# Numerical features in two row halves of the array, taken in turn by even and odd output tiles

**Trace summary.** The page is one execution under the profiler, slowest core; times in us unless marked ns, Lnnn a source line. Parts: engine busy times, 40 slices in busy tenths (PEclk is TensorE's granted clock), DMA queues, the critical chain, the costliest instruction groups (busy, mean ns, idle before and its releaser), DMA issues.

```text
span 649.7 us, 8446 instructions
## 1 busy us (share of the span) xinstructions
PE 598.2 (92%) x3200; PEld 541.6 (83%) x3200; DVE 248.6 (38%) x419; ACT 259.0 (40%) x370; POOL 407.8 (63%) x423
## 2 busy tenths in 40 slices
PE   0195999989599999999999999999999999999997
PEld 0195999989599999999999888888887888888884
DVE  6344678412251432525263143162243234050214
ACT  4022456343253543346364223262335232361324
POOL 6777777777777777777777777777777770000000
PEclk9998999999799999999999999999999999999999
DMA  7658889898678885988887476766665576555500
GB/s 249 250 146 298 253 304 327 286 341 269 183 244 281 276 270 152 309 281 273 291 284 220 145 233 219 227 219 221 221 219 156 161 225 200 188 193 193 195 29 1
DMA packets 53126, 146.74 MB, mean 226 GB/s; under 512 B 10923, under 2 KB 11701, under 8 KB 53086
## 3 DMA queue, kind: packets, MB, share of 16 engines
q1 hardware_dynamic: 39764, 132.54, 58.8%
q0 software_dynamic: 13312, 13.66, 10.8%
q10 hardware_dynamic: 10, 0.01, 0.0%
HBM read 133.05 MB, written 13.12 MB: 225 GB/s over the span
## 4 chain that ended last, share of the span: by engine, by line
PE 72%; POOL 19%; issue 6%; DMA 1%; DVE 1%; ACT 0%; SPq 0%; DVEq 0%
PE bank L514 22%; PE bank L515 22%; PE bank L516 22%; POOL rows L229 19%; PE bank L525 2%; PE bank L524 2%; PE bank L530 1%; DMA rows<-emb,idx 1%; PE bank L544 1%; PE bank L528 0%; DMA par<-params 0%; DVE x_l L406 0%; DVE turned L400 0%; ACT x_h L264 0%; PE bank L615 0%
## 5 line engine op out<-in xcount | busy, mean ns | idle before, releaser
L229 POOL DMA_INDIRECT rows<-emb,idx x416 | 406.1, 976 | 129.0 <-issue 126.5
L243 ACT CAST w_h<-w_in 128x1024 fp32r<-128x1024 f32 x125 | 128.9, 1048 | 220.3 <-PE bank L516 103.9
L514 PE MATMUL bank<-x_h,w_h 128*128 128x384 f32 (+2 forms) x520 | 183.2, 352 | 16.9 <-DVE x_l L406 16.9
L515 PE MATMUL bank<-x_l,w_h 128*128 128x384 f32 (+2 forms) x520 | 182.3, 351 | 0.0
L516 PE MATMUL bank<-x_h,w_l 128*128 128x384 f32 (+2 forms) x520 | 182.2, 350 | 0.0
L514 PEld LDWEIGHTS bank<-x_h,w_h 128*128 128x128 f32 x520 | 100.6, 193 | 26.2 <-DVE x_l L406 18.1
L514 PE MATMUL bank<-even_h,w_h 128*128 128x384 f32 (+2 forms) x310 | 107.4, 347 | 0.1
L515 PEld LDWEIGHTS bank<-x_l,w_h 128*128 128x128 f32 x520 | 100.7, 194 | 8.1
L516 PEld LDWEIGHTS bank<-x_h,w_l 128*128 128x128 f32 x520 | 100.5, 193 | 8.1
L516 PE MATMUL bank<-even_h,w_l 128*128 128x384 f32 (+2 forms) x310 | 107.2, 346 | 0.0
L515 PE MATMUL bank<-even_l,w_h 128*128 128x384 f32 (+2 forms) x310 | 107.2, 346 | 0.0
(11 more groups left out here) (68 smaller groups left out, 462.6 us busy)
## 6 DMA issues: line engine op xcount, KB each, us to landing
w_l<-lo_kept SPq DMA_DIRECT2D x100, 512.0 KB, 3.9
w_in<-w0e SPq DMA_DIRECT2D x65, 512.0 KB, 6.6
w_in<-w SPq DMA_DIRECT2D x60, 512.0 KB, 5.1
lo_kept<-w_l SPq DMA_DIRECT2D x25, 512.0 KB, 6.4
rows<-emb,idx POOLq DMA_INDIRECT x416
h_f<-w SPq DMA_DIRECT2D x1, 512.0 KB, 5.1
h_f<-w0n SPq DMA_DIRECT2D x1, 308.0 KB
cat_in<-cat SPq DMA_DIRECT2D x1, 208.0 KB, 2.5
```

The lines of the kernel that those rows point to most:

```text
L229: pool.indirect_dma_start(rows[q][:, c, :], None, emb, bass.IndirectOffsetOnAxis(ap=idx[:, at:at + 1], axis=0)).then_inc(rows_here[q], 16)
L243: nc.scalar.copy(w_h[:, s, :], w_in[:, s, :]).then_inc(w_hi, 1)
L514: nc.tensor.matmul(dst, wh[:, cols], xh, start=False, stop=False)
L515: nc.tensor.matmul(dst, wh[:, cols], xl, start=False, stop=False)
```

**Timings so far.**

| what | value |
|---|---|
| time, median of 3 | 647.89 us |
| profiled execution, its own time | 651.5 us |
| its span | 649.7 us |
| PE busy | 598.2 us (92%) |
| PE weight loads busy | 541.6 us (83%) |
| GpSimd busy | 407.8 us (63%) |
| VectorE busy | 248.6 us (38%) |
| ScalarE busy | 259.0 us (40%) |
| mean granted TensorE clock | 0.988 |

**Task.**

```python
x = concat([numerical_features, emb_flat], axis=1)       # 2048 x (13 + 26*64)
linear_out = relu(x @ w_wide + b_wide)
h = x
for w, b in ((w0, b0), (w1, b1), (w2, b2), (w3, b3)):    # widths 1024, 1024, 512, 256
    h = relu(h @ w + b)
return sigmoid(h @ w4 + b4 + linear_out)                 # w4: 256 x 1
```

**Patch.** The features and their weights stand in partitions 0 to 44 and once more in 64 to 108. A copy holds three blocks of 13 rows, at 0, 13 and 32 of it. The host writes the same values to all of them; VectorE multiplies by a column of ones and zeros and subtracts the rounded product, which leaves the low part where the column is one and the value, rounded, where it is zero. The matmul of an even output tile reads partitions 0 to 44 and that of an odd one 64 to 108. The memsets and ScalarE's two copies for the features and their weights are gone.

```diff
+HALF = P // 2
+ROWS = BLK + NUM
+NROWS = HALF + ROWS
...
-        num_in = sb("num_in", [BLK + NUM, UNIT])
-        num_x = sb("num_x", [P, UNIT], F32R)
-        num_w = sb("num_w", [P, D0], F32R)
+        num_in = sb("num_in", [NROWS, UNIT])
+        num_x = sb("num_x", [NROWS, UNIT], F32R)
+        num_m = sb("num_m", [NROWS, UNIT], F32R)
+        num_w = sb("num_w", [NROWS, D0], F32R)
...
-            pool.memset(raw(num_w[:]), 0.0)
-            pool.memset(raw(num_x[:]), 0.0).then_inc(const_set, 1)
...
-            def split_num(u, n):
-                act.wait_ge(num_here, 16 * (u + 1))
-                nc.scalar.copy(num_x[0:BLK + NUM, 0:n], num_in[:, 0:n]).then_inc(num_hi, 1)
...
-            nc.scalar.copy(num_w[0:2 * BLK + NUM, :], wn_in).then_inc(fixed_hi, 1)
...
             def split_num(u, n):
-                dve.wait_ge(num_hi, u + 1)
+                dve.wait_ge(num_here, 16 * (u + 1))
+                nc.vector.tensor_scalar(num_m[:, 0:n], num_in[:, 0:n], par[0:NROWS, COL_MX:COL_MX + 1], None, ALU.mult).then_inc(num_hi, 1)
                 dve.wait_ge(wide_added, ADDS * u + 2)
...
-                nc.vector.tensor_tensor(num_x[2 * BLK:2 * BLK + NUM, 0:n], num_in[0:NUM, 0:n], raw(num_x[0:NUM, 0:n]),
-                                        ALU.subtract).then_inc(num_split, 1)
+                dve.wait_ge(num_hi, u + 1)
+                nc.vector.tensor_tensor(num_x[:, 0:n], num_in[:, 0:n], raw(num_m[:, 0:n]), ALU.subtract).then_inc(num_split, 1)
...
+            dve.wait_ge(wn_here, 16)
+            nc.vector.tensor_scalar(wn_m, wn_in, par[0:NROWS, COL_MW:COL_MW + 1], None, ALU.mult).then_inc(wn_hi, 1)
+            dve.wait_ge(wn_hi, 1)
+            nc.vector.tensor_tensor(num_w[:], wn_in, raw(wn_m), ALU.subtract).then_inc(fixed_lo, 1)
...
-            nc.vector.tensor_tensor(num_w[BLK:BLK + NUM, :], wn_in[0:NUM, :], raw(num_w[0:NUM, :]), ALU.subtract).then_inc(fixed_lo, 1)
...
             def numerical(u, n, m):
 
-                nc.tensor.matmul(bank[m][:, 0:n], num_w[:, m * P:(m + 1) * P], num_x[:, 0:n], start=True, stop=False)
+                rows_of = slice(m % 2 * HALF, m % 2 * HALF + ROWS)
+                nc.tensor.matmul(bank[m][:, 0:n], num_w[rows_of, m * P:(m + 1) * P], num_x[rows_of, 0:n], start=True, stop=False)
```

More of the change, by code:

```diff
@@ L36 @@
 COL_AT = COL_B4 + 1
-COLS = COL_AT + 2 * Q
+COL_MX, COL_MW = COL_AT + 2 * Q, COL_AT + 2 * Q + 1
+COLS = COL_MW + 1
+HALF = P // 2
+ROWS = BLK + NUM
+NROWS = HALF + ROWS
 def before(u, size):
@@ L130, in build @@
         x_hi, x_split = sem("x_hi"), sem("x_split")
-        num_hi, num_split = sem("num_hi"), sem("num_split")
+        num_hi, num_split, wn_hi = sem("num_hi"), sem("num_split"), sem("wn_hi")
         wide_added, wide_hi, wide_split = sem("wide_added"), sem("wide_hi"), sem("wide_split")
@@ L170, in raw @@
             return ap.bitcast(F32)
-        wn_in = h_f[0:2 * BLK + NUM, 0:2, :].rearrange("p s n -> p (s n)")
+        wn_m = even_h[0:NROWS, 0:2, :].rearrange("p s n -> p (s n)")
+        wn_in = h_f[0:NROWS, 0:2, :].rearrange("p s n -> p (s n)")
         w3_in = h_f[:, 2:4, :].rearrange("p s n -> p (s n)").rearrange("p (k n) -> p k n", k=M2)
@@ L293, in start_unit @@
                 split_x(u, n, 0)
-                split_num(u, n)
             def unit(u, n, n_next):
@@ L335, in _ @@
             nc.scalar.copy(w3_h[:], w3_in).then_inc(fixed_hi, 1)
-            act.wait_ge(wn_here, 16)
-            act.wait_ge(const_set, 2)
-            nc.scalar.copy(num_w[0:2 * BLK + NUM, :], wn_in).then_inc(fixed_hi, 1)
             act.wait_ge(params_here, 16)
@@ L489, in _ @@
             nc.vector.tensor_tensor(w3_l[:], w3_in, raw(w3_h[:]), ALU.subtract).then_inc(fixed_lo, 1)
+            dve.wait_ge(wn_here, 16)
+            nc.vector.tensor_scalar(wn_m, wn_in, par[0:NROWS, COL_MW:COL_MW + 1], None, ALU.mult).then_inc(wn_hi, 1)
+            dve.wait_ge(wn_hi, 1)
+            nc.vector.tensor_tensor(num_w[:], wn_in, raw(wn_m), ALU.subtract).then_inc(fixed_lo, 1)
             dve.wait_ge(fixed_hi, 2)
-            nc.vector.tensor_tensor(num_w[BLK:BLK + NUM, :], wn_in[0:NUM, :], raw(num_w[0:NUM, :]), ALU.subtract).then_inc(fixed_lo, 1)
-            dve.wait_ge(fixed_hi, 3)
             nc.vector.tensor_tensor(w4_l[:], par[:, COL_W4:COL_W4 + M3], raw(w4_h[:]), ALU.subtract).then_inc(fixed_lo, 1)
@@ L641, in _ @@
             pe.wait_ge(fixed_lo, 3)
-            pe.wait_ge(const_set, 2)
+            pe.wait_ge(const_set, 1)
             pe.wait_ge(x_split, 2)
@@ L660, in tiles, with stacked, ones_at @@
         return np.concatenate([full, last])
-    def stacked(a, times):
-        out = np.zeros((BLK * (times - 1) + NUM, a.shape[1]), a.dtype)
-        for g in range(times):
-            out[BLK * g:BLK * g + NUM] = a
+    def stacked(a):
+        out = np.zeros((NROWS, a.shape[1]), a.dtype)
+        for at in (0, NUM, BLK, HALF, HALF + NUM, HALF + BLK):
+            out[at:at + NUM] = a
+        return out
+    def ones_at(at):
+        out = np.zeros((P, 1), np.float32)
+        for r in (at, HALF + at):
+            out[r:r + NUM] = 1
         return out
@@ L679 @@
         np.broadcast_to(np.asarray(L0_rec_b_wide), (P, 1)), np.broadcast_to(np.asarray(L0_rec_b4), (P, 1)),
-        first_row.astype(np.float32), (first_row + VOCAB - 1).astype(np.float32)], axis=1)
+        first_row.astype(np.float32), (first_row + VOCAB - 1).astype(np.float32), ones_at(0), ones_at(NUM)], axis=1)
     cat = np.asarray(r_cat_features)
@@ L685 @@
     arrays = {
-        "num_t": stacked(np.asarray(r_numerical_features).T, 2), "cat": np.concatenate([cat_full, cat_last], axis=1),
+        "num_t": stacked(np.asarray(r_numerical_features).T), "cat": np.concatenate([cat_full, cat_last], axis=1),
         "emb": np.asarray(L0_rec_emb_tables).reshape(TABLES * VOCAB, EMB),
-        "w0e": tiles(w0), "w0n": stacked(w0[:NUM], 3), "w1": np.asarray(L0_rec_w1), "w2": np.asarray(L0_rec_w2),
+        "w0e": tiles(w0), "w0n": stacked(w0[:NUM]), "w1": np.asarray(L0_rec_w1), "w2": np.asarray(L0_rec_w2),
         "w3": np.asarray(L0_rec_w3), "params": params,
```

**Predicted.** GpSimd's indirect DMAs were taken to bound the kernel until about 171 us, then TensorE's matmuls. From 647.9 us, 1.9 saved and 2.2 added gave 648.2 us, no measurable difference, within 645.8 to 651.2.

**Effect.** The edit cost 3.9% of the run time.

The changed kernel took 674.64 us (median; 672.8 to 674.94), and the kernel before took 648.48 us beside it. The ratio is 1.0386, with a 95% interval of 1.036 to 1.0412: 3.9% slower, where no measurable difference was predicted.

The account below looks back on a forecast made before the run.

Parts of the forecast that it names:

- TensorE's part: Numerical matmuls of the three later units: side-by-side running saves 1.9 us, changes of height add 2.2 us, up to 2.9.
- larger feature and weight loads at the start: Opening: these loads were to end well before the first matmul at 30.0 us, so no time was added for them.
- the loads of the later units: Feature loads issued in later units: the prediction did not mention them and gave them no time.
- VectorE's new work: One more multiply per unit, estimated at 0.4 to 0.7 us; VectorE has slack there, so nothing was added.
- six changes: Each later unit, between half-height and full-height matmuls: at most 0.16 us each, 18 changes up to 2.9 us, about three quarters taken.
- three turns of 0.23 us saved: Each later unit: eight matmul turns become five, saving three turns at 0.17, 0.23 and 0.23 us, 1.9 us in all.
- the gathers as the bound of the first two units: Until about 171 us GpSimd's indirect DMAs set the time, so TensorE's savings in the first two units are waited away.
- TensorE's stream as the bound behind them: From about 171 us TensorE's matmuls set the time, with the numerical matmuls directly on the chain in three later units.

**Why the prediction was wrong.**

The prediction was 648.2 us, no difference, and it named only TensorE's part as uncertain. The kernel took 674.6 us beside 648.5.

**The main cause: the loads of the features and of their weights, 109 rows each, run on one DMA engine.** The prediction said that larger feature and weight loads at the start end well before the first matmul at 30.0 us, and gave the loads of the later units no term at all. That step failed. With nothing changed in the kernel before but the rows loaded, 109 instead of 45 (features) and 77 (their weights), it took 673.2 us beside 650.1. With 111 rows, more bytes but a count that three divides, it took 651.3 us. In the opening the DMA engines were 17% busy instead of 89%, and the first matmul started at 46.3 us.

**It was not the opening that cost the time.** With the weights alone brought to 112 rows the first matmul started at 35.4 us, and the kernel still took 673.5 us. The opening's delay goes into slack, because GpSimd's gathers run meanwhile and set when unit 2 can begin. What costs is the feature load that every unit but the last issues in the middle of the weight stream, for the next one. The weight loads beside and behind it are held up: in the changed kernel's chain two of them took 21.84 us and a third 16.12 us. That they wait for their share of the one engine that the features occupy is the reading that fits; no row here tells the DMA engines apart. The longest wait of ScalarE for such weights rose from 4.3 to 14.1 us.

**VectorE does not only have slack, it can stop GpSimd.** The prediction gave VectorE's new work no term, because it has slack there (it is 38% busy). With 112 rows instead of 109 in the changed kernel, a count that 16 divides, it still took 659.1 us beside 650.1. Most of that comes with the subtraction that was widened from 13 rows to over 100, of the same duration: put into the kernel before, together with loads of 112 rows, it gave 656.9 us beside 649.4. Loads of 111 rows without it gave 651.3 beside 649.4, so up to about 1.9 of the 7.5 us may be the loads'. The subtraction stands at the head of a run of subtractions (eight more in the opening), each with two inputs in SBUF. Behind it GpSimd's indirect DMA, normally 0.94 us, waits for the end of the run, 4.58 us once and 3.43 us once, and the end of unit 1 hangs on GpSimd's stream. Behind the 13-row subtraction the same eight let it through. Why is open: the wide one also no longer moves data between rows, as the 13-row one did, and no run separates that from its height. The Trainium skill bears on this: "SBUF — State Buffer", section "Who interferes with whom", says that a VectorE instruction with two SBUF inputs contends with a GpSimd instruction that reads SBUF, as the indirect DMA does for its indices. The trace agrees: an indirect DMA of 1.09 us ended 0.82 us after the subtraction that it met. Behind the wide subtraction the hold lasted over the whole run. The same section infers that such a VectorE instruction spares descriptor generation; the indirect DMA that took 5.71 us speaks against that here, and the measurement decides. The multiply by the mask, the other new work on VectorE, is not it: moved to ScalarE it left 658.8 us, and alone in the kernel before, over its 45 and 77 rows, it gave 651.2 us beside 649.4.

**The two causes do not add.** Alone they give about 23 and 7.5 us, together 26 us. Both delay the first two units, and it is likely, though not shown, that the waits of one cover those of the other. How much of the second is left in the changed kernel was not isolated. There unit 2 began 6.5 us late, with both stalls in the trace; with the wide loads alone and no such stall it began 10.2 us late.

**TensorE's part was right in kind and mis-sized.** Two matmuls in different halves of the rows do run side by side, and a change between half and full height does cost time. The prediction took 0.12 us for each of six changes, 0.16 at most, and three turns of 0.23 us saved. In the last unit the trace shows 0.53 us more for all three groups together. If the three turns (0.68 us) were saved in full, the six changes cost 1.21 us, 0.20 us each, by this estimate above the bound. The single half-height matmul between full ones is the worst: 1.08 us where it stood in 0.68. Over the three later units that is 1.7 us, where 0.3 was forecast. With 112 rows everywhere and the numerical matmuls in one piece the kernel took 658.7 us, and in halves 659.1, so in the time it does not show. The Trainium skill, "TensorEngine Tiling (Array Packing)", section "Key Properties", says that changing the tiling mode drains TensorE; the trace, with its 0.20 us for each change, agrees.

For the kernel before, the gathers as the bound of the first two units, and TensorE's stream as the bound behind them, were read rightly.

**What to carry to other kernels.**

Look at the row count of every load before its bytes: 109 rows, a prime, went to one DMA engine and held up what was queued behind them, and padding to a count with more divisors costs little (111 rows, 1.9 us in this kernel). An engine that is idle half the time can still be the one that blocks another: where GpSimd issues gathers on the path, look at the runs of two-input VectorE operations beside them. Half-height matmuls between full-height ones pay for the change: here a group of five came out about even, and groups of one and two lost 0.17 to 0.40 us each.

**What the runs showed of the hardware.**

- A load of 109 rows on the queue stopped the issue of the next one for 19.84 us, so that it delays loads that have not even been issued.
- 111 rows cost 22 us less than 109, in the kernel before with nothing else changed (651.3 and 673.2 us).
- An indirect DMA of GpSimd, normally 0.94 us, took 5.71 us beside a run of VectorE's two-input subtractions, and ended 0.82 us after it. So it was, with 4.58 to 5.71 us, in all seven kernels with a subtraction of 109 or 112 rows at the head of the run. Four kernels with the same eight subtractions behind a 13-row one that moves data between rows had none over 1.6 us.
- Elsewhere such a DMA was held for one VectorE instruction only, even where the next had already started: it took 1.62 us, and ended 0.82 us after the end of a subtraction of 112 rows.
- A small operation of 13 rows by 2 elements, put into such a run, did not break it (659.5 us).
- Six changes between half and full height in the last unit cost TensorE 1.21 us, 0.20 us each, by an estimate that counts three turns of 0.23 us as saved.
